# Rounding a weight matrix to -1, 0, 1 on GpSimd by way of an 8-bit integer tile (cross-attention and quantized FFN, eight cores)

## The chip, the cores and the metric

The kernel runs on the 8 cores of one Trainium2 chip. Every core does its own part and nothing is exchanged between them. The time is the device time of the slowest core in microseconds (us), as a median over runs.

## What is computed

One layer of cross-attention and one feed-forward layer, for a batch of 4 with 512 tokens of width 512. The attention has 32 heads of 16 and rotated positions. What bears on the change is the feed-forward layer, whose two weight matrices are used in a form with three values:

```python
def weight_quant(w):
    scale = 1.0 / jnp.maximum(jnp.mean(jnp.abs(w)), 1e-05)
    return jnp.clip(jnp.round(w * scale), -1.0, 1.0) / scale

h = bit_linear(rms_norm(x, gamma), w1)        # w1: 2048 x 512
h = jax.nn.gelu(h, approximate=False)
return bit_linear(h, w2)                      # w2: 512 x 2048
```

`bit_linear` also rounds its input to integers from -127 to 127, row by row. Both scales are means over a whole matrix, so no element can be rounded before the whole matrix is on the chip and has been summed.

## The kernel before

Two cores share a batch element: each takes 256 queries and all 512 keys. The program of each engine is written out by hand, in order, with semaphores between engines; nothing is moved by a scheduler. The order in the `with nc.Block()` part is the order in which each engine runs.

**Stages.** First come the projections of q, k and v, the rotation, and the splitting of q and k into bf16 parts (to about 56 us in the profiled run). Then the heads go through in eight groups of four (groups 0 to 7). For each group TensorE makes logits twice. `logits_a` (L436) makes them for the row maxima, which VectorE takes with `take_max` (L917, eight per group, two groups ahead of the rest); `split_high` and `split_low` (L927, L931) cut the eight maxima into two bf16 parts, and `turn_max` (L451) on TensorE turns them. ScalarE's `copy_max` (L733) copies these rows out; `logits_b` (L474) then makes the logits with the maximum subtracted; ScalarE's `exponent` (L747) follows, then `values` (L490) on TensorE, and ScalarE's `copy_out` (L739) copies the group's result. `logits_a` has two PSUM banks, so that each one waits until VectorE has taken the maximum from the one two before.

**After the last group** VectorE inverts the softmax sums and scales the outputs (`invert` L959, `scale` L963), masks and joins the last two groups (`mask_paired` L974, `join_outputs` L980, which needs the last `copy_out`), and divides by their sums (`scale_last` L986 and L989). TensorE projects the outputs of two blocks of 128 tokens, n = 0 and 1: `project_out` (L522) for three chunks of heads, `project_last` (L527) for the joined rest. `normalize(n)` (L995 to L1009) on VectorE then makes the integer input of the feed-forward layer; in the middle of it GpSimd computes two powers (`power(n)`, L1152 and L1155). `turn_q` and `copy_q` transpose the result, and the two layers with gelu between them follow.

**The weights.** Each matrix is 128 x 8192 fp32 in `w_raw` and goes through in eight pieces of 1024 columns; m is the matrix, c the piece, and pieces are also counted through, k = 8 m + c. ScalarE sums absolute values (L683, L693); TensorE and VectorE make the scale in groups 1 and 5 (`sum_weights` L507, `scale_weights` L942 and L943, semaphore `w_scaled`). On GpSimd, `round_piece` (L1134) multiplies a piece by the scale and adds 1.5 x 2^23 in place, which rounds it to an integer, and `whole_piece` (L1144) subtracts that number again and writes the integer as bf16 to `tern`. These integers lie between -2 and 2. They are brought to -1, 0, 1 by `cut_piece` (L950) on VectorE for pieces 0 to 9, and by `sign_piece` (L699) on ScalarE for pieces 10 to 15. Where VectorE makes its cuts stands in a table:

```python
CUTS = {(3, 3): (0,), (3, 5): (1,), (4, 3): (2,), (5, 3): (3,), (5, 5): (4,), (6, 7): (5, 6, 7)}
LAST_CUTS = 8, 9
```

A key is (group, maximum after which the cut stands); those of group 6 and the last two stand behind the maxima, the latter after `pick_rows`. ScalarE's six signs stand behind its last `copy_out` and ahead of `copy_q(0)`. On GpSimd, `power(0)` stands between `round_piece(1, 7)` and `whole_piece(1, 7)`.

`filler` is a bf16 tile of zeros, 128 x 512, which TensorE multiplies eleven times at the start and which nothing reads later. The tiles of the feed-forward layer lie in `w_raw`, so `normalize` waits until GpSimd has made 13 pieces.

Of the kernel before, what the change touches and what calls it, by code (L numbers as in the profile page):

```python
# [19 lines left out]
F32 = mybir.dt.float32  # L20
BF16 = mybir.dt.bfloat16
ALU = mybir.AluOpType
ACT = mybir.ActivationFunctionType
# [17 lines left out]
GROUPS = HEADS // GH  # L41
# [5 lines left out]
A_TILES = GH * QT  # L47
# [4 lines left out]
SUM_PIECE = 1024  # L52
SUM_PIECES = CH * HIDDEN // SUM_PIECE
# [5 lines left out]

CUTS = {(3, 3): (0,), (3, 5): (1,), (4, 3): (2,), (5, 3): (3,), (5, 5): (4,), (6, 7): (5, 6, 7)}  # L60

LAST_CUTS = 8, 9
VECTOR_CUTS, SIGNED = 10, 6
EARLY = 4
# [32 lines left out]
def build(nc, A):  # L97

    out_dram = nc.dram_tensor("out_dram", (OCH, 2 * GH, 2, HD, QUERIES), F32, kind="Internal").ap()
    with ExitStack() as ctx:  # L100
# [44 lines left out]


        early = Room(tern[:, :, :].rearrange("p m c -> p (m c)").bitcast(F32))
        wq = early.take(CH, DIM)
# [72 lines left out]
        pool_made = sem("pool_made")  # L221
        w_rounded, signs_made, cut_made = sem("w_rounded"), sem("signs_made"), sem("cut_made")

# [32 lines left out]
        with nc.Block() as block:  # L256
# [108 lines left out]
            def _(pe):  # L365
# [173 lines left out]
                def first_layer(n, part):  # L539

                    if n == 0 and part == 0:
                        pe.wait_ge(cut_made, SUM_PIECES)
                        pe.wait_ge(exp_done, KT * GROUPS)
                    pe.wait_ge(q_copied, n + 1)
                    if n > 0:
                        pe.wait_ge(gelu_done, QUARTERS * (n - 1) + part + 1)
                    w1 = tern[:, 0, :].rearrange("p (c n) -> p c n", c=CH)
                    for c in range(CH):
                        mm = pe.matmul(ps_b[part // 2][:, bass.ts(part % 2, QUARTER)], q_int_t[:, n, c, :], w1[:, c, bass.ts(part, QUARTER)],  # L549
                                       start=(c == 0), stop=(c == CH - 1))  # L550
                    mm.then_inc(h_done, 1)
# [15 lines left out]
                def second_layer(n, part):  # L567

                    if n == 0 and part == 0:
                        pe.wait_ge(cut_made, VECTOR_CUTS)  # L570
                        pe.wait_ge(signs_made, SIGNED)
                    if part == 0:
                        pe.wait_ge(x1_copied, n + 1)
                    pe.wait_ge(h_copied, QUARTERS * n + part + 1)
                    w2 = tern[:, 1, :].rearrange("p (c n) -> p c n", c=HCH)
                    for c in range(QUARTER // P * part, QUARTER // P * (part + 1)):
                        mm = pe.matmul(ps_a[n][:, :], h_int_t[:, n, c, :], w2[:, c, :], start=(c == 0), stop=(c == HCH - 1))  # L577
                    if part == QUARTERS - 1:
                        mm.then_inc(y_summed, 1)
# [96 lines left out]
            def _(act):  # L676
# [17 lines left out]

                def sign_piece(k):

                    act.wait_ge(pool_made, k + 1)
                    piece = tern[:, 1, bass.ts(k - SUM_PIECES, SUM_PIECE)]
                    act.activation(piece, piece, ACT.Sign).then_inc(signs_made, 1)  # L699

                def copy_xt(n):
# [113 lines left out]
                act.activation(table_warmer[:, 1:2], w_mean[:, 0:1], ACT.Gelu)  # L815
                for k in range(SIGNED):
                    sign_piece(VECTOR_CUTS + k)
                copy_q(0)
# [16 lines left out]
            def _(dve):  # L835
# [108 lines left out]

                def cut_piece(k):

                    m, c = divmod(k, SUM_PIECES)
                    dve.wait_ge(pool_made, k + 1)
                    piece = tern[:, m, bass.ts(c, SUM_PIECE)]
                    dve.tensor_scalar(piece, piece, 1.0, -1.0, ALU.min, ALU.max).then_inc(cut_made, 1)  # L950

                def cut_pieces(g, n):
                    for k in CUTS.get((g, n), ()):
                        cut_piece(k)

                def invert(c, t):
# [112 lines left out]
                for g in range(GROUPS):  # L1069
                    if g == TOTAL_GROUPS[0]:  # L1070
                        add_sums(0)
                    for n in range(A_TILES):
                        if g + 2 < GROUPS:
                            take_max(g + 2, n)
                        if g + 2 < GROUPS:
                            cut_pieces(g, n)
                        if n == 0 and g == TOTAL_GROUPS[1]:
# [6 lines left out]
                    if g == GROUPS - 3:  # L1084

                        for c in range(OCH - 1):
                            for t in range(QT):
                                invert(c, t)
                            scale(c)
                    if g + 2 >= GROUPS:  # L1090
                        cut_pieces(g, A_TILES - 1)
                pick_rows()
                for k in LAST_CUTS:
                    cut_piece(k)
                mask_paired()
# [15 lines left out]
            def _(pool):  # L1111
# [17 lines left out]
                def round_piece(m, c):  # L1129

                    if c == 0:
                        pool.wait_ge(w_scaled, m + 1)
                    piece = w_raw[:, m, bass.ts(c, SUM_PIECE)]
                    pool.tensor_scalar(piece, piece, w_scale[:, m:m + 1], ROUND, ALU.mult, ALU.add).then_inc(w_rounded, 1)  # L1134

                def whole_piece(m, c):
# [6 lines left out]
                    pool.wait_ge(w_rounded, SUM_PIECES * m + c + 1)  # L1143
                    pool.tensor_scalar(tern[:, m, bass.ts(c, SUM_PIECE)], w_raw[:, m, bass.ts(c, SUM_PIECE)], -ROUND, 1.0, ALU.add, ALU.mult).then_inc(pool_made, 1)  # L1144

# [116 lines left out]
```

## Time and profile before

| | us |
|---|---|
| median of 3 runs | 139.56 (138.44 to 141.4) |
| the profiled execution's own time | 141.25 |
| span of its slowest core, core 5, shown here | 139.3 |
| spans of its 8 cores | 134.5 to 139.3 |
| busy on core 5: TensorE, VectorE, ScalarE, GpSimd | 116.8, 106.7, 92.8, 68.6 |

The profile is of one execution on its slowest core. Each engine runs its instructions in order; a row gives start, duration and, in square brackets, how long the engine stood idle before it and what ended that. PE is TensorE, DVE VectorE, ACT ScalarE, POOL GpSimd, SPq the queue that issues DMAs. A `tern<-tern` row of L950 is a cut, one of L699 a sign.

### The profile page before, as it was taken

How to read it: one execution, taken by the hardware profiler on the slowest of the kernel's cores; microseconds unless marked ns; L12 is line 12 of the kernel's file. 1: busy time of each engine (PE TensorE's matmuls, PEld its weight loads, DVE VectorE, ACT ScalarE, POOL GpSimd, SP SyncE). 2: the span in 40 equal slices, each digit the busy share in tenths (PEclk: the TensorE clock that was granted, in tenths of full speed). 3: DMA queues.
4: the chain of work that ended last, by engine and by line, in shares of the span. 5: the costliest groups of instructions: out<-in, count | busy, mean ns of one | idle time of the engine just before them, and what ended most of it. 6: DMA issues, size and time to landing. Idle time of an engine off the chain costs nothing.

```text
span 139.3 us, 2092 instructions; the slowest of 8 cores (134.5 to 139.3 us)
## 1 busy us (share of the span) xinstructions
PE 116.8 (84%) x707; PEld 56.2 (40%) x707; DVE 106.7 (77%) x211; ACT 92.8 (67%) x132; POOL 68.6 (49%) x78
## 2 busy tenths in 40 slices
PE   6893799999948699989279988997999497989990
PEld 2252658666714213434024343443454042335440
DVE  1718767798887777887705989899999998999902
ACT  3591311283697899997496979875897946877340
POOL 4006600457636413039999724038999923139800
PEclk9999559999999959999856999999999999999999
DMA  3999889389948999907992645731110000000011
GB/s 39 269 314 313 284 113 189 91 167 261 259 70 281 329 273 334 255 6 188 384 365 82 112 60 141 274 109 45 43 37 5 0 0 2 0 0 2 0 75 75
DMA packets 11995, 20.36 MB, mean 146 GB/s; under 512 B 1432, under 2 KB 9240, under 8 KB 10960
## 3 DMA queue, kind: packets, MB, share of 16 engines
q1 hardware_dynamic: 11984, 20.23, 53.4%
q8 instruction: 5, 0.08, 0.3%
q14 instruction: 6, 0.05, 0.1%
HBM read 13.90 MB, written 1.31 MB: 109 GB/s over the span
## 4 chain that ended last, share of the span: by engine, by line
DVE 33%; PE 22%; SPq 19%; DMA 14%; issue 5%; ACT 3%; POOL 2%; POOLq 0%
SPq L264 9%; SPq L271 8%; DVE neg_max L917 6%; DMA x_in<-in_x 6%; DMA w_raw<-in_w 5%; DVE tern L950 5%; DMA q_t<-w_raw 4%; DVE sums_t L959 4%; PE ps_o L490 3%; PE ps_b L474 3%; PE ps_b L390 3%; PE ps_a L577 2%; PE ps_a L436 2%; PE ps_b L379 2%; SPq L293 2%
## 5 line engine op out<-in xcount | busy, mean ns | idle before, releaser
L917 DVE TENSOR_REDUCE neg_max<-ps_a 128x1 f32<-128x512 f32 x64 | 40.9, 684 | 12.7 <-PE ps_a L436 12.7
L747 ACT ACTIVATE weights<-ps_b 128x1024 f32<-128x1024 f32 x32 | 32.1, 1022 | 2.5 <-PE ps_b L474 1.9
L1134 POOL TENSOR_SCALAR w_raw<-w_raw,w_scale 128x1024 f32<-128x1024 f32 x16 | 19.1, 1194 | 15.8 <-DVE w_scale L943 15.8
L490 PE MATMUL ps_o<-weights,v 128*32 128x256 f32 x256 | 21.6, 415 | 3.9 <-ACT weights L747 3.6
L436 PE MATMUL ps_a<-k_t,q_t 96*128 96x512 bf16 x64 | 22.4, 410 | 2.5 <-DVE neg_max L917 1.4
L474 PE MATMUL ps_b<-q_t,k_t 104*128 104x256 bf16 x128 | 20.1, 282 | 2.7 <-ACT q_t L729 1.9
L1144 POOL TENSOR_SCALAR tern<-w_raw 128x1024 bf16<-128x1024 f32 x16 | 16.9, 1056 | 1.8 <-POOL w_raw L1134 0.7
L474 PEld LDWEIGHTS ps_b<-q_t,k_t 104*128 104x128 bf16 x128 | 11.4, 100 | 13.0 <-issue 7.4
L436 PEld LDWEIGHTS ps_a<-k_t,q_t 96*128 96x128 bf16 x64 | 6.0, 101 | 14.6 <-DVE neg_max L917 10.9
L390 PE MATMUL ps_b<-tern 128*128 128x256 f32 x32 | 9.9, 447 | 0.8 <-ACT tern L703 0.8
L490 PEld LDWEIGHTS ps_o<-weights,v 128*32 128x32 f32 x256 | 5.8, 112 | 11.7 <-ACT weights L747 5.9
L693 ACT ACTIVATE tern<-w_raw 128x1024 bf16<-128x1024 f32 x8 | 8.4, 1053 | 3.1 <-DMA w_raw<-in_w 3.1
L1119 POOL TENSOR_TENSOR w_raw<-w_raw 128x768 f32<-128x768 f32 x3 | 5.4, 1810 | 10.2 <-DVE w_raw L888 10.2
L888 DVE TENSOR_TENSOR w_raw<-ps_b,weights 64x512 f32<-64x512 f32 (+1 forms) x16 | 8.9, 555 | 0.2
L379 PE MATMUL ps_b<-tern 128*128 128x512 f32 x16 | 8.8, 678 | 0.0
L950 DVE TENSOR_SCALAR tern<-tern 128x1024 bf16<-128x1024 bf16 x10 | 8.5, 877 | 0.0
L683 ACT ACTIVATE tern<-w_raw 128x1024 bf16<-128x1024 f32 x8 | 8.4, 1051 | 0.1
L390 PEld LDWEIGHTS ps_b<-tern 128*128 128x128 f32 x32 | 7.1, 226 | 3.3 <-issue 2.2
L1127 POOL TENSOR_TENSOR w_raw<-w_raw 128x768 bf16<-128x768 f32 x3 | 4.9, 1643 | 6.9 <-ACT w_raw L722 6.9
L577 PE MATMUL ps_a<-tern,w_raw 128*128 128x512 bf16 x32 | 8.1, 379 | 0.0
L549 PE MATMUL ps_b<-tern,w_raw 128*128 128x512 bf16 x32 | 7.4, 379 | 0.8 <-ACT w_raw L752 0.8
L699 ACT ACTIVATE tern<-tern 128x1024 bf16<-128x1024 bf16 x6 | 5.9, 1044 | 3.1 <-POOL tern L1144 3.1
(142 smaller groups left out, 180.7 us busy)
## 6 DMA issues: line engine op xcount, KB each, us to landing
w_raw<-in_w SPq DMA_DIRECT2D x7, 1024.0 KB, 9.1
k_t<-w_raw SPq DMA_DIRECT2D x24, 128.0 KB, 5.2
q_t<-w_raw SPq DMA_DIRECT2D x24, 64.0 KB, 5.0
tern<-in_wq SPq DMA_DIRECT2D x1, 1024.0 KB, 10.1
w_raw<-in_w SPq DMA_DIRECT2D x2, 512.0 KB, 7.1
out_dram<-o_sb SPq DMA_DIRECT2D x6, 128.0 KB, 2.5
wout<-in_wout SPq DMA_DIRECT2D x1, 768.0 KB, 4.6
tern<-in_wk SPq DMA_DIRECT2D x1, 512.0 KB, 5.2
```

Of the source, the lines that this page charges most:

```text
L264: sp.dma_start(k_t[term_rows(term), 2 * c:2 * c + 2, :, :].rearrange("d g h t -> d (g h) t"), parts[:, c % 2, part, 0:KEYS]).then_inc(qk_l ...
L271: sp.dma_start(q_t[term_rows(term), 2 * c:2 * c + 2, :, :].rearrange("d g h t -> d (g h) t"), parts[:, c % 2, part, KEYS:SPAN]).then_inc(q ...
L379: mm = pe.matmul(ps_b[c % 2][:, 0:KEYS], wk[:, cc, bass.ts(c, P)], ctx_t[:, cc, :], start=(cc == 0), stop=(cc == CCH - 1))
L390: mm = pe.matmul(ps_b[c % 2][:, KEYS:SPAN], wq[:, cc, bass.ts(c, P)], x_t[:, cc, :], start=(cc == 0), stop=(cc == CH - 1))
L436: pe.matmul(ps_a[k % 2][:, :], q_t[0:ROWS, g % SLOTS, h, bass.ts(t, P)], k_t[0:ROWS, g % SLOTS, h, :], start=True, stop=True).then_inc(a_d ...
L474: mm = pe.matmul(ps_b[k % 2][:, bass.ts(h, QUERIES)], k_t[0:ROWS + MROWS, g % SLOTS, h, bass.ts(kt, P)], q_t[0:ROWS + MROWS, g % SLOTS, h, ...
L490: mm = pe.matmul(ps_o[bass.ts(h, 32), 0:QUERIES], columns[:, at:at + 2 * HD], weights[:, kt, bass.ts(h, QUERIES)], start=(kt == 0), stop=( ...
L747: act.activation(weights[:, kt, :], ps_b[kt % 2][:, :], ACT.Exp, scale=SCALE).then_inc(exp_done, 1)
L917: dve.tensor_reduce(neg_max[:, g, n:n + 1], ps_a[k % 2][:, :], AX.X, ALU.max, negate=True).then_inc(a_taken, 1)
L950: dve.tensor_scalar(piece, piece, 1.0, -1.0, ALU.min, ALU.max).then_inc(cut_made, 1)
L1134: pool.tensor_scalar(piece, piece, w_scale[:, m:m + 1], ROUND, ALU.mult, ALU.add).then_inc(w_rounded, 1)
L1144: pool.tensor_scalar(tern[:, m, bass.ts(c, SUM_PIECE)], w_raw[:, m, bass.ts(c, SUM_PIECE)], -ROUND, 1.0, ALU.add, ALU.mult).then_inc(pool_ ...
```

## The change

GpSimd's first pass multiplies by the scale, takes the larger of that and -1, and writes 8-bit integers to a tile that lies on `filler`; the second takes the smaller of that and 1 and writes bf16 to `tern`. The conversion to the 8-bit integer does the rounding. All sixteen pieces of both matrices go this way. There is one 8-bit tile, so each first pass has a new wait for the second pass of the piece before. VectorE's ten cuts and ScalarE's six signs are gone, and the layers wait for `pool_made` alone.

```diff
+I8 = mybir.dt.int8
-CUTS = {(3, 3): (0,), (3, 5): (1,), (4, 3): (2,), (5, 3): (3,), (5, 5): (4,), (6, 7): (5, 6, 7)}
-LAST_CUTS = 8, 9
+        clipped = filler[:, :].bitcast(I8)
...
 def first_layer(n, part):
-                        pe.wait_ge(cut_made, SUM_PIECES)
+                        pe.wait_ge(pool_made, SUM_PIECES)
...
 def second_layer(n, part):
-                        pe.wait_ge(cut_made, VECTOR_CUTS)
-                        pe.wait_ge(signs_made, SIGNED)
+                        pe.wait_ge(pool_made, 2 * SUM_PIECES)
...
-                for k in range(SIGNED):
-                    sign_piece(VECTOR_CUTS + k)
...
-                        if g + 2 < GROUPS:
-                            cut_pieces(g, n)
...
-                    if g + 2 >= GROUPS:
-                        cut_pieces(g, A_TILES - 1)
                 pick_rows()
-                for k in LAST_CUTS:
-                    cut_piece(k)
...
 def round_piece(m, c):
                     if c == 0:
                         pool.wait_ge(w_scaled, m + 1)
-                    piece = w_raw[:, m, bass.ts(c, SUM_PIECE)]
-                    pool.tensor_scalar(piece, piece, w_scale[:, m:m + 1], ROUND, ALU.mult, ALU.add).then_inc(w_rounded, 1)
+                    if m + c > 0:
+                        pool.wait_ge(pool_made, SUM_PIECES * m + c)
+                    pool.tensor_scalar(clipped, w_raw[:, m, bass.ts(c, SUM_PIECE)], w_scale[:, m:m + 1], -1.0, ALU.mult, ALU.max).then_inc(w_rounded, 1)
...
 def whole_piece(m, c):
                     pool.wait_ge(w_rounded, SUM_PIECES * m + c + 1)
-                    pool.tensor_scalar(tern[:, m, bass.ts(c, SUM_PIECE)], w_raw[:, m, bass.ts(c, SUM_PIECE)], -ROUND, 1.0, ALU.add, ALU.mult).then_inc(pool_made, 1)
+                    pool.tensor_scalar(tern[:, m, bass.ts(c, SUM_PIECE)], clipped, 1.0, None, ALU.min).then_inc(pool_made, 1)
```

On VectorE, from the scale of the second matrix (L943) to the join, the program before reads:

```order
L943 RECIPROCAL w_scale<-w_mean 128x1
L917 TENSOR_REDUCE neg_max<-ps_a 128x1
L950 TENSOR_SCALAR tern<-tern 128x1024
L917 TENSOR_REDUCE neg_max<-ps_a 128x1 x2
L927 CAST neg_parts<-neg_max 128x4x2
L931 TENSOR_TENSOR neg_parts<-neg_max,neg_parts 128x4x2
...
L950 TENSOR_SCALAR tern<-tern 128x1024 x3
L968 TENSOR_REDUCE own_rows<-row_picks 128x2
L950 TENSOR_SCALAR tern<-tern 128x1024 x2
L974 TENSOR_SCALAR o_last<-o_sb,own_rows 128x256
```

Here is the same place in the program after, whose line numbers are lower by 10 at the start of the piece and by 21 at its end (L907 is `take_max`, L921 `split_low`, L953 `mask_paired`):

```order
L933 RECIPROCAL w_scale<-w_mean 128x1
L907 TENSOR_REDUCE neg_max<-ps_a 128x1 x3
L917 CAST neg_parts<-neg_max 128x4x2
L921 TENSOR_TENSOR neg_parts<-neg_max,neg_parts 128x4x2
...
L947 TENSOR_REDUCE own_rows<-row_picks 128x2
L953 TENSOR_SCALAR o_last<-o_sb,own_rows 128x256
```

One cut is gone ahead of the split of the last maxima and five ahead of the mask; the rest keeps its order.

On GpSimd, the last pieces of the second matrix before, with what each waits for:

```order
L1134 TENSOR_SCALAR w_raw<-w_raw,w_scale 128x1024
L1144 TENSOR_SCALAR tern<-w_raw 128x1024 [waits w_rounded]
L1134 TENSOR_SCALAR w_raw<-w_raw,w_scale 128x1024
L1152 TENSOR_TENSOR w_raw<-w_raw,minus_half 128x1 [waits power_ready]
L1155 TENSOR_SCALAR w_raw<-w_raw 128x1 [waits powered]
L1144 TENSOR_SCALAR tern<-w_raw 128x1024 [waits w_rounded]
```

And the same place after, where L1108 is the first pass, L1118 the second, L1126 and L1129 the two powers:

```order
L1108 TENSOR_SCALAR filler<-w_raw,w_scale 128x1024 [waits pool_made]
L1118 TENSOR_SCALAR tern<-filler 128x1024 [waits w_rounded]
L1108 TENSOR_SCALAR filler<-w_raw,w_scale 128x1024 [waits pool_made]
L1126 TENSOR_TENSOR w_raw<-w_raw,minus_half 128x1 [waits power_ready]
L1129 TENSOR_SCALAR w_raw<-w_raw 128x1 [waits powered]
L1118 TENSOR_SCALAR tern<-filler 128x1024 [waits w_rounded]
```

Nothing moves on GpSimd: as many passes stand in the same order, with other types and one more wait each.

## Rows read from the trace of the kernel before

**Rows 1.** The page: the chain that ended last, by line.

```profile
SPq L264 9%; SPq L271 8%; DVE neg_max L917 6%; DMA x_in<-in_x 6%; DMA w_raw<-in_w 5%; DVE tern L950 5%; DMA q_t<-w_raw 4%; DVE sums_t L959 4%; PE ps_o L490 3%; PE ps_b L474 3%; PE ps_b L390 3%; PE ps_a L577 2%; PE ps_a L436 2%; PE ps_b L379 2%; SPq L293 2%
```

**Rows 2.** The page's groups: busy us, mean ns; then idle before and releaser.

```profile
L1134 POOL TENSOR_SCALAR w_raw<-w_raw,w_scale 128x1024 f32<-128x1024 f32 x16 | 19.1, 1194 | 15.8 <-DVE w_scale L943 15.8
...
L1144 POOL TENSOR_SCALAR tern<-w_raw 128x1024 bf16<-128x1024 f32 x16 | 16.9, 1056 | 1.8 <-POOL w_raw L1134 0.7
...
L1119 POOL TENSOR_TENSOR w_raw<-w_raw 128x768 f32<-128x768 f32 x3 | 5.4, 1810 | 10.2 <-DVE w_raw L888 10.2
...
L950 DVE TENSOR_SCALAR tern<-tern 128x1024 bf16<-128x1024 bf16 x10 | 8.5, 877 | 0.0
```

**Rows 3.** The waits of TensorE, 75 to 117 us: total, times, longest.

```profile
PE ps_a L527 <- DVE o_last L989: 1.2, 1, 1.2
PE ps_t L451 <- DVE neg_parts L931: 1.0, 1, 1.0
PE ps_a L436 <- DVE neg_max L917: 0.8, 3, 0.3
PE ps_a L522 <- DVE o_t L963: 0.6, 1, 0.6
```

**Rows 4.** The timeline of TensorE: start us, duration us, instruction, idle before.

```profile
96.78 0.28 PE L451 MATMUL ps_t<-ident_bf,neg_parts 128*8 128x128 bf16 x2 [0.96 <-DVE neg_parts L931]
...
109.11 1.13 PE L522 MATMUL ps_a<-wout,o_t 128*128 128x512 f32 x2 [0.61 <-DVE o_t L963]
111.47 1.13 PE L527 MATMUL ps_a<-wout_last,o_last 128*128 128x512 f32 x2 [1.24 <-DVE o_last L989]
```

**Rows 5.** The timeline of VectorE from 91 us: cuts, split, join, `normalize`.

```profile
91.15 0.42 DVE L950 TENSOR_SCALAR tern<-tern 128x1024 bf16<-128x1024 bf16 x1
...
93.31 1.00 DVE L950 TENSOR_SCALAR tern<-tern 128x1024 bf16<-128x1024 bf16 x1
...
95.75 0.98 DVE L931 TENSOR_TENSOR neg_parts<-neg_max,neg_parts 128x8 bf16<-128x8 f32 x1
...
101.38 2.77 DVE L950 TENSOR_SCALAR tern<-tern 128x1024 bf16<-128x1024 bf16 x3
...
104.13 1.52 DVE L950 TENSOR_SCALAR tern<-tern 128x1024 bf16<-128x1024 bf16 x2
...
108.97 1.25 DVE L980 SCALAR_TENSOR_TENSOR o_last<-o_sb,own_rows,o_last 128x256 f32<-128x256 f32 x1
...
111.13 0.29 DVE L989 TENSOR_TENSOR o_last<-o_last,inv_last 128x128 f32<-128x128 f32 x1
...
115.22 0.21 DVE L1003 TENSOR_SCALAR w_raw<-w_raw 128x1 f32<-128x1 f32 x1
```

**Rows 6.** The timeline of ScalarE: the last `copy_out` and the last sign.

```profile
106.22 0.39 ACT L739 ACTIVATE o_sb<-ps_o 128x256 f32<-128x256 f32 x1 [0.76 <-PE ps_o L490]
...
115.98 1.06 ACT L699 ACTIVATE tern<-tern 128x1024 bf16<-128x1024 bf16 x1 [3.13 <-POOL tern L1144]
```

**Rows 7.** The timeline of GpSimd: three passes of matrix 0, then matrix 1 and `power(0)`.

```profile
63.57 1.12 POOL L1134 TENSOR_SCALAR w_raw<-w_raw,w_scale 128x1024 f32<-128x1024 f32 x1
64.77 1.04 POOL L1144 TENSOR_SCALAR tern<-w_raw 128x1024 bf16<-128x1024 f32 x1
65.79 1.12 POOL L1134 TENSOR_SCALAR w_raw<-w_raw,w_scale 128x1024 f32<-128x1024 f32 x1
...
92.91 1.12 POOL L1134 TENSOR_SCALAR w_raw<-w_raw,w_scale 128x1024 f32<-128x1024 f32 x1 [7.88 <-DVE w_scale L943]
...
109.94 1.27 POOL L1134 TENSOR_SCALAR w_raw<-w_raw,w_scale 128x1024 f32<-128x1024 f32 x1
113.89 0.56 POOL L1152 TENSOR_TENSOR w_raw<-w_raw,minus_half 128x1 f32<-128x1 f32 x1 [2.68 <-DVE w_raw L998]
114.55 0.27 POOL L1155 TENSOR_SCALAR w_raw<-w_raw 128x1 f32<-128x1 f32 x1
114.90 1.04 POOL L1144 TENSOR_SCALAR tern<-w_raw 128x1024 bf16<-128x1024 f32 x1
```

More of the change, by code:

```diff
@@ L58 @@
 TOTAL_GROUPS = (1, 5)
-CUTS = {(3, 3): (0,), (3, 5): (1,), (4, 3): (2,), (5, 3): (3,), (5, 5): (4,), (6, 7): (5, 6, 7)}
-LAST_CUTS = 8, 9
-VECTOR_CUTS, SIGNED = 10, 6
 EARLY = 4
@@ L221, in build @@
         pool_made = sem("pool_made")
-        w_rounded, signs_made, cut_made = sem("w_rounded"), sem("signs_made"), sem("cut_made")
+        w_rounded = sem("w_rounded")
         selector_made, first_selector, selectors, v_ones = sem("selector_made"), sem("first_selector"), sem("selectors"), sem("v_ones")
@@ L693, in sum_second @@
                     act.activation(junk[:, 0:SUM_PIECE], w_raw[:, 1, bass.ts(c, SUM_PIECE)], ACT.Abs, accum_out=w_sums2[:, c:c + 1]).then_inc(w_summed2, 1)
[L695 to L699, printed above, removed]
                 def copy_xt(n):
@@ L943, in scale_weights @@
                     dve.reciprocal(w_scale[:, m:m + 1], w_mean[:, m:m + 1]).then_inc(w_scaled, 1)
[L945 to L953, printed above, removed]
-                        cut_piece(k)
                 def invert(c, t):
@@ L1089, in _ @@
                             scale(c)
-                    if g + 2 >= GROUPS:
-                        cut_pieces(g, A_TILES - 1)
                 pick_rows()
-                for k in LAST_CUTS:
-                    cut_piece(k)
                 mask_paired()
```

## The prediction

> **What bounds the kernel now.** I read the page's chain first. The cuts on VectorE (L950) are 5% of the chain that ended last [rows 1], about 7 of 139.3 us, while the ten of them are busy for 8.5 us [rows 2]. So most of their time lies where VectorE is being waited for, and the signs of ScalarE do not stand in the chain at all. The chain names the engine that was last, not what is gained without it; for that I went to the waits of TensorE, which runs nearly without a break from 75 us on. From there to 117 us it waits for VectorE six times, 3.6 us in all [rows 3]. Those waits are what a lighter VectorE can give back, since behind each of them TensorE's own work is next in line. Three stand at the maxima (0.8 us together), one at the turned maxima of the last group (0.96 us), one at the last scaled chunk (0.61 us) and one at the last projection of block 0 (1.24 us) [rows 3, 4].
>
> VectorE's rows show the cuts just ahead of these places: one of 1.00 us ahead of the split at 95.75, and five from 101.38 to 105.65 ahead of the mask, the last inverses and the join at 108.97 [rows 5]. A cut that meets nothing takes 0.42 us, the mean is 0.88 us [rows 2, 5]; the longer ones lie on passes of GpSimd.
>
> GpSimd, last, is idle for 7.88 us ahead of the second matrix and for 2.68 us ahead of `power(0)` [rows 7]. The second idle stretch is the reserve that the change can use up.
>
> **The change part by part.** All times below are those of the profiled execution, core 5.
>
> *The four cuts inside the groups 3 to 5, ahead of the second scale.* They cost 8.5 - 1.00 - 2.77 - 1.52 = 3.2 us of VectorE [rows 2, 5], but TensorE waited for maxima only 0.8 us there [rows 3]; ScalarE's exponentials and sums fill much of the rest. The bounds are 0 (the next wait takes over) and 3.2 us. I take 0.7, nearest to the waits.
>
> *The cut at 93.31.* Without it the last two maxima and the split come about 0.9 us earlier. The split took 0.98 us where GpSimd was in a pass, and may hit a pass again. TensorE's transposes, which waited 0.96 us for it [rows 4], are then next behind TensorE's own matmuls. I take 0.9; the bounds are 0 (the split just misses one pass and waits for the next) and 0.96.
>
> *The five cuts from 101.38 on.* 4.29 us of VectorE go [rows 5]. The join would then be reached at 108.97 - 4.29 = 104.68, but it needs the last `copy_out`, which ends at 106.61 [rows 6]: from here on ScalarE is late, not VectorE. From the join's start to `project_last(0)` there are 111.47 - 108.97 = 2.50 us, so by VectorE's path the projection could start at 106.61 + 2.50 = 109.1. By TensorE's path it starts when its two waits are gone, at 111.47 - 0.61 - 1.24 = 109.62 [rows 4]. TensorE's is the later one, the gain is 1.85 us, and VectorE has 0.5 us to spare. The join already carries a meeting with GpSimd (1.25 us), the product L989 took 0.29 us without one [rows 5]. If L989 meets a pass of 1.12 us [rows 7], the projection slips by up to 0.6 us, and the gain is 1.25. I take 1.7.
>
> The Trainium skill ("SBUF — State Buffer", practical consequences under the engine ports) says that a VectorE instruction with two SBUF inputs waits for the whole of a GpSimd instruction that reads SBUF, where that came first. The split and the join at 0.98 and 1.25 us agree with it, L989 at 0.29 us met none. By that rule alone this term would be 1.25 and the sum about 0.45 us smaller.
>
> *ScalarE's six signs.* They are gone; the last one ended at 117.04 [rows 6]. What follows there, `copy_q(0)`, waits for `turn_q(0)` on TensorE, which is behind `project_last(1)`; I cost the removal at nothing. ScalarE only becomes free earlier.
>
> *The waits on TensorE for the finished weights.* They fall on a count of GpSimd's that is complete before them: the last pass ends at 115.94 [rows 7], and the second layer stands behind the whole first layer of both blocks on TensorE. Nothing.
>
> *GpSimd's passes.* As many as before, in the same order. No row here shows a pass with an 8-bit side. The nearest rows: 1.12 us for 1024 columns fp32 to fp32, 1.04 for fp32 to bf16 [rows 7], so that a narrower output did not cost more; a far row, a two-input instruction, took 1810 ns for 768 columns [rows 2], which makes 2.41 us for 1024. I take 1.12 and 1.04, the same operation of the same shape, as before; the ends are 0.95 (as much again saved by the narrower side) and 2.41.
>
> The Trainium skill ("GPSIMD Engine Reference", section 3.1) gives a one-input body of up to two operations about one element per cycle and partition, and names no type; by it both passes would stay as they are and the sum too. No run so far shows that for 8 bits.
>
> *The new wait.* A second pass that waits for its first starts 0.08 us after it (63.57 + 1.12 = 64.69, start 64.77), while the next first pass, which waited for nothing, starts 0.02 us before the end of the second [rows 7]. With a wait there too, a pair takes 2.32 us instead of 2.22, and 0.7 us are added up to the last first pass of matrix 1. Behind it on GpSimd stands `power(0)`, for which `normalize(0)` waits.
>
> *Is GpSimd ready in time?* The second matrix starts at 92.91 - 0.7 = 92.2, and its last first pass ends at 92.2 + 7 x 2.32 + 1.12 = 109.6; with 0.3 for meetings with VectorE (without the cuts there are fewer than before, when this end came at 111.21 [rows 7]), 109.9. `power(0)` is asked for at 113.89 - 3.3 = 110.6. So there are 0.7 us to spare, and 0.4 more because the powers ended at 114.82 and VectorE used them at 115.22 [rows 5, 7]. The idle 2.68 us shrink to about 0.7. Fifteen passes stand ahead, so d us more per pass cost 15 d - 1.1 us. The overlap of the last second pass with `normalize(0)` stays what it was, both having moved together.
>
> **The sum.** 0.7 + 0.9 + 1.7 = 3.3 us. From `project_last(0)` on everything is the same work. The profiled execution would take 141.25 - 3.3 = 137.95. It lies 1.7 us above the median of the three runs, so against the median 139.56 - 3.3 = 136.3 us, 2.4% less. About 2%, 2.8 us, is what a measurement of this kernel can tell from no change.
>
> **The rivals.**
>
> *Hidden: GpSimd becomes the bound.* If the 8-bit passes take 0.1 to 0.25 us more each, or meet VectorE more, `power(0)` comes 0.4 to 2.7 us late by 15 d - 1.1, and the gain is 0.6 to 2.9 us; or the waits at the maxima and the split come back under other names, which leaves 1.85 or less. For it: the reserve is only 1.1 us, and first passes did grow to 1.27 us where they met VectorE [rows 7]. Against it: the meetings were with the cuts, which go. Time about 138.2.
>
> *Slower: the conversion from 8 bits runs at the price of the far row.* If the second pass takes 2.41 us, a pair takes 1.12 + 0.08 + 2.41 + 0.08 = 3.69 us and the last first pass ends 7 x (3.69 - 2.32) = 9.6 us later; less the 1.1 in reserve, `power(0)` and all behind it come 8.5 us late. Net of the gain 8.5 - 3.3 = 5.2 us slower: 144.8. The point from which it decides is d = 0.29 us per pass (15 d - 1.1 = 3.3), passes of about 1.4 us; over 2% slower from d = 0.48. For it: nothing in the trace shows such a pass. Against it: bf16 was no dearer than fp32.
>
> *More is hidden behind the cuts.* If the groups 3 to 5 give 1.5 us and no meeting follows, the gain is 1.5 + 0.96 + 1.85 = 4.3: 135.3. This belongs to the forecast's own range, 135 to 137.6.
>
> **How the numbers follow.** The forecast has 0.62: 0.48 with more than 2.8 us gained, 0.14 with less, since its middle is only 0.5 us beyond that line. The hidden gain has 0.23, all within 2%. The slow passes have 0.15: 0.14 beyond 2%, 0.01 short of it. Together faster 0.48, within 2% 0.38, slower 0.14. The range begins at 134.6, 0.7 us below the largest gain, for the scatter of the median, and ends at 141.2: that takes in the hidden gain, passes with d up to about 0.4, and the upper one of the runs before, and leaves out little more than the slow passes.
>
> **What would show it right or wrong.** Right: first and second passes of 1.0 to 1.15 us, pairs 2.3 us apart; TensorE's waits for L989, L931 and the last scaled chunk gone or below 0.3 us; the join waiting for the last `copy_out`; GpSimd idle for 0.3 to 1.2 us ahead of `power(0)`; from `project_last(0)` to the end as many us as before, 139.3 - 111.47 = 27.8. Wrong: passes of 1.4 us or more; `normalize(0)` waiting for the powers; `project_last(0)` still waiting over 1 us for VectorE; or the groups 3 to 5 no shorter, with TensorE waiting for ScalarE instead.

## The result and the profile after

The changed kernel takes 196.56 us (median of 4 runs, 196.25 to 198.23), against 140.01 us (138.44 to 141.4) for the kernel before: a ratio of 1.41, interval 1.395 to 1.428. The forecast was 136.3 us. Since in some runs one half of the chip runs at a lower clock and takes longer (in the longest run of the kernel before, 146.35 us, two cores of one half had 0.80 and 0.82), the times of the experiments are medians of the undisturbed runs alone: for the kernel before 139.48 us beside e1 to e4, 139.57 (a single run) beside e8 to e11 and 139.81 beside e12 to e14, with a ratio and an interval where there were enough of them.

The chain that ended last, by line, on the page of the changed kernel. Where VectorE's maxima and the DMA queue stood before [rows 1], there now stand GpSimd's two passes, L1108 and L1118, with 52% of 194.8 us:

```profile
POOL filler L1108 31%; POOL tern L1118 21%; PE ps_b L389 4%; DMA x_in<-in_x 4%; PE ps_a L435 4%; DVE neg_max L907 3%; PE ps_b L548 3%; PE ps_b L378 3%; PE ps_b L473 2%; PE ps_a L575 2%; PE ps_t L403 2%; PE ps_o L489 2%; DVE w_raw L1005 1%; PE ps_o L403 1%; DVE w_raw L1007 1%
```

The timeline of GpSimd in the changed kernel, on its slowest core (start, duration, instruction): the first two passes, the last of matrix 0 and the bias, the start and the end of matrix 1, and one pass of the hidden layer's rounding, whose operations the change left alone.

```profile
60.52 3.70 POOL L1108 TENSOR_SCALAR filler<-w_raw,w_scale 128x1024 int8<-128x1024 f32 x1 [9.23 <-DVE w_scale L933]
64.41 2.78 POOL L1118 TENSOR_SCALAR tern<-filler 128x1024 bf16<-128x1024 int8 x1 [0.18 <-POOL filler L1108]
...
111.05 2.77 POOL L1118 TENSOR_SCALAR tern<-filler 128x1024 bf16<-128x1024 int8 x1
113.79 2.48 POOL L1122 TENSOR_TENSOR x_in<-x_in,bias 128x512 f32<-128x512 f32 x2
116.26 3.71 POOL L1108 TENSOR_SCALAR filler<-w_raw,w_scale 128x1024 int8<-128x1024 f32 x1
...
163.23 3.71 POOL L1108 TENSOR_SCALAR filler<-w_raw,w_scale 128x1024 int8<-128x1024 f32 x1
166.90 0.57 POOL L1126 TENSOR_TENSOR w_raw<-w_raw,minus_half 128x1 f32<-128x1 f32 x1
...
181.40 0.69 POOL L1135 TENSOR_SCALAR w_raw<-w_raw 128x512 f32<-128x512 f32 x1
```

The first pass takes 3.71 us where it took 1.12, the second 2.77 where it took 1.04 [rows 7], and there is no idle time ahead of `power(0)` any more. GpSimd works from 60.5 to 167 us with no gap above 0.2 us. Three waits on it hold the rest up (waits of the changed kernel: total us, times, longest):

```profile
PE ps_a L514 <- POOL x_in L1122: 20.7, 1, 20.7
DVE w_raw L974 <- POOL tern L1118: 20.4, 1, 20.4
DVE w_raw L982 <- POOL w_raw L1129: 15.6, 1, 15.6
```

TensorE waits 20.7 us for the bias, which stands behind matrix 0 on GpSimd, and with it waits most of the last two groups of heads. VectorE then waits 20.4 us at the start of `normalize(0)` for the thirteenth piece, and 15.6 us in its middle for the powers behind the last first pass. Matrix 1 starts at 116.26 us instead of 92.91, 23.4 us late; its passes up to the last first one take 166.94 - 116.26 = 50.7 us instead of 18.3; and the 2.7 us of idle time ahead of the powers are used up. 23.4 + 32.4 - 2.7 = 53.1 us, and `power(0)` is 166.90 - 113.89 = 53.0 us late.

From `power(0)` to the end it is 27.9 us instead of 25.4. Two stretches of the changed kernel, by windows (length; busy us of PE, PEld, DVE, ACT, POOL; then granted clock, DMA share, GB/s):

```profile
146.00:167.00 21.00, 0.00 (x0) 0.00 (x0) 2.38 (x5) 0.00 (x0) 20.46 (x8) 0.50 0.00 0
167.00:175.00 8.00, 4.47 (x14) 1.76 (x15) 6.03 (x16) 2.51 (x5) 4.35 (x5) 0.50 0.00 1
```

and the stretch of the kernel before that answers to the second:

```profile
113.90:121.00 7.10, 6.04 (x24) 2.35 (x24) 6.51 (x18) 4.17 (x7) 2.67 (x5) 1.00 0.01 1
```

TensorE's next work and the first twelve matmuls of the first layer, by its timeline in the changed kernel:

```profile
169.75 0.61 PE L535 MATMUL ps_t<-ident_bf,w_raw 128*128 128x128 bf16 x4 [36.06 <-DVE w_raw L988]
171.14 5.28 PE L548 MATMUL ps_b<-tern,w_raw 128*128 128x512 bf16 x12 [0.78 <-ACT w_raw L744]
```

and the same twelve in the kernel before:

```profile
117.92 2.75 PE L549 MATMUL ps_b<-tern,w_raw 128*128 128x512 bf16 x12 [0.78 <-ACT w_raw L752]
```

TensorE stood idle for 36 us, the granted clock was 0.50 (1.2 GHz) in the last 21 of them, and it was still 0.50 when the first layer began; before, that layer began at 1.00 (2.4 GHz). The twelve matmuls take 5.28 us instead of 2.75, and that is the 2.5 us. 53.0 + 2.5 = 55.5 us is the whole difference of the two spans, 194.8 and 139.3.

The slow passes hold VectorE up for a part of their length only. Two products of two SBUF inputs on VectorE, from its timeline in the changed kernel:

```profile
127.38 0.85 DVE L968 TENSOR_TENSOR o_last<-o_last,inv_last 128x128 f32<-128x128 f32 x1
...
129.13 0.29 DVE L968 TENSOR_TENSOR o_last<-o_last,inv_last 128x128 f32<-128x128 f32 x1
```

and the GpSimd pass that both lie in:

```profile
127.04 2.77 POOL L1118 TENSOR_SCALAR tern<-filler 128x1024 bf16<-128x1024 int8 x1
```

The first product begins 0.34 us into the pass and ends 1.19 us into it; the second begins at 2.09 and takes the 0.29 us that it takes without a meeting. So the rule of the Trainium skill that the prediction cites, that such an instruction waits for the whole of GpSimd's, does not hold for these passes. On all eight cores, the splits, scalings and products that began 1.1 us or more into a slow pass took 0.20, 0.42 and 0.29 us, their shortest times.

### The profile page after: what moved, and what is told of

The parts are those of the page before. It is cut to its first block, busy times and chain, and to the rows that moved or that the text cites. A ratio compares the mean times of both kernels' runs of the same rounds, so it can differ in the third digit from the quotient of the medians.

```text
span 194.8 us, 2076 instructions; the slowest of 8 cores (190.5 to 194.8 us)
## 1 busy us (share of the span) xinstructions
PE 120.7 (62%) x707; PEld 57.4 (29%) x707; DVE 98.8 (51%) x201; ACT 87.1 (45%) x126; POOL 136.8 (70%) x78
## 4 chain that ended last, share of the span: by engine, by line
POOL 54%; PE 24%; DVE 11%; DMA 4%; issue 4%; ACT 2%; SPq 1%; POOLq 0%; DVEq 0%; ACTq 0%
POOL filler L1108 31%; POOL tern L1118 21%; PE ps_b L389 4%; DMA x_in<-in_x 4%; PE ps_a L435 4%; DVE neg_max L907 3%; PE ps_b L548 3%; PE ps_b L378 3%; PE ps_b L473 2%; PE ps_a L575 2%; PE ps_t L403 2%; PE ps_o L489 2%; DVE w_raw L1005 1%; PE ps_o L403 1%; DVE w_raw L1007 1%
## 5 line engine op out<-in xcount | busy, mean ns | idle before, releaser
L1108 POOL TENSOR_SCALAR filler<-w_raw,w_scale 128x1024 int8<-128x1024 f32 x16 | 59.6, 3725 | 10.6 <-DVE w_scale L933 9.2
L907 DVE TENSOR_REDUCE neg_max<-ps_a 128x1 f32<-128x512 f32 x64 | 41.2, 685 | 12.9 <-PE ps_a L435 12.5
L1118 POOL TENSOR_SCALAR tern<-filler 128x1024 bf16<-128x1024 int8 x16 | 44.4, 2773 | 1.5 <-POOL filler L1108 0.3
L535 PE MATMUL ps_t<-ident_bf,w_raw 128*128 128x128 bf16 x4 | 0.6, 308 | 36.1 <-DVE w_raw L988 36.1
L473 PE MATMUL ps_b<-q_t,k_t 104*128 104x256 bf16 x128 | 20.9, 291 | 2.2 <-ACT q_t L721 1.9
L744 ACT ACTIVATE w_raw<-ps_t 128x512 bf16<-128x512 bf16 x1 | 0.6, 598 | 43.6 <-PE ps_t L535 43.6
L514 PE MATMUL ps_a<-x_in,ident 128*128 128x512 f32 x4 | 3.1, 860 | 20.7 <-POOL x_in L1122 20.7
L953 DVE TENSOR_SCALAR o_last<-o_sb,own_rows 128x256 f32<-128x256 f32 x1 | 0.4, 353 | 23.4 <-ACT o_sb L731 23.4
L974 DVE BATCH_NORM_STATS2 w_raw<-ps_a 128x6 f32<-128x512 f32 x2 | 1.4, 694 | 20.4 <-POOL tern L1118 20.4
L548 PE MATMUL ps_b<-tern,w_raw 128*128 128x512 bf16 x32 | 10.1, 474 | 0.8 <-ACT w_raw L744 0.8
L1135 POOL TENSOR_SCALAR w_raw<-w_raw 128x512 f32<-128x512 f32 x5 | 4.2, 840 | 8.1 <-DVE w_raw L1001 8.0
```

The costliest lines, as they stand in the source:

```text
L473: mm = pe.matmul(ps_b[k % 2][:, bass.ts(h, QUERIES)], k_t[0:ROWS + MROWS, g % SLOTS, h, bass.ts(kt, P)], q_t[0:ROWS + MROWS, g % SLOTS, h, ...
L907: dve.tensor_reduce(neg_max[:, g, n:n + 1], ps_a[k % 2][:, :], AX.X, ALU.max, negate=True).then_inc(a_taken, 1)
L1108: pool.tensor_scalar(clipped, w_raw[:, m, bass.ts(c, SUM_PIECE)], w_scale[:, m:m + 1], -1.0, ALU.mult, ALU.max).then_inc(w_rounded, 1)
L1118: pool.tensor_scalar(tern[:, m, bass.ts(c, SUM_PIECE)], clipped, 1.0, None, ALU.min).then_inc(pool_made, 1)
```

## The experiments

Two theories stood at first. **8-bit**: a GpSimd pass with an 8-bit side is slow; the slow rival of the prediction was of this kind. **Operation**: what is slow is max and min, which GpSimd did not do before. Beside them, **integer**: any conversion between fp32 and an integer type. The passes differ from before in type and in operation at once, so the first runs change one of the two.

### The same operations on fp32 (e1_fp32)

```diff
-pool.tensor_scalar(clipped, w_raw[:, m, bass.ts(c, SUM_PIECE)], w_scale[:, m:m + 1], -1.0, ALU.mult, ALU.max)
+piece = w_raw[:, m, bass.ts(c, SUM_PIECE)]
+pool.tensor_scalar(piece, piece, w_scale[:, m:m + 1], -1.0, ALU.mult, ALU.max)
...
-pool.tensor_scalar(tern[:, m, bass.ts(c, SUM_PIECE)], clipped, 1.0, None, ALU.min)
+pool.tensor_scalar(tern[:, m, bass.ts(c, SUM_PIECE)], piece, 1.0, None, ALU.min)
```

> The changed kernel with the same operations (times the scale, larger of that and -1; smaller of that and 1), the same waits and order, but the tile between the passes is fp32, in place in w_raw. The rounding is left out. Theory 8-bit (an 8-bit side makes a GpSimd pass slow) and theory integer (any conversion between fp32 and an integer type does): passes of 1.0 to 1.15 us, pairs 2.3 us apart, and the gain that was forecast, 136 to 137.5 us. Theory operation (max and min are what is slow): first passes of 3.7, second ones of 2.8 us, and 195 to 198 us.

Measured: 197.04 us against 139.48, ratio 1.41 (1.394 to 1.429). The groups by line of its GpSimd (busy us, mean ns):

```profile
L1108 POOL TENSOR_SCALAR w_raw<-w_raw,w_scale 128x1024 f32<-128x1024 f32 x16 | 59.3, 3708 | 10.7 <-DVE w_scale L933 9.3
L1118 POOL TENSOR_SCALAR tern<-w_raw 128x1024 bf16<-128x1024 f32 x16 | 44.4, 2773 | 1.5 <-POOL w_raw L1108 0.3
```

No 8-bit and no integer side is left, and both passes are as slow as in the change. The whole loss is in the operations.

### The 8-bit tile with the old operations (e2_int8_add, e11_int8_timed)

```diff
-pool.tensor_scalar(clipped, ..., w_scale[:, m:m + 1], -1.0, ALU.mult, ALU.max)
+pool.tensor_scalar(clipped, ..., w_scale[:, m:m + 1], 0.0, ALU.mult, ALU.add)
-pool.tensor_scalar(tern[...], clipped, 1.0, None, ALU.min)
+pool.tensor_scalar(tern[...], clipped, 0.0, 1.0, ALU.add, ALU.mult)
```

> The changed kernel with the 8-bit tile, but the passes multiply and add 0, and add 0 and multiply by 1, as the old ones did; the clip to -1, 0, 1 is left out. Theory 8-bit and theory integer: passes stay at 3.7 and 2.8 us, 195 to 198 us. Theory operation: 1.0 to 1.15 us and 136 to 138 us.

A single run took 135.17 us. The groups by line:

```profile
L1108 POOL TENSOR_SCALAR filler<-w_raw,w_scale 128x1024 int8<-128x1024 f32 x16 | 18.2, 1138 | 17.4 <-DVE w_scale L933 16.1
L1118 POOL TENSOR_SCALAR tern<-filler 128x1024 bf16<-128x1024 int8 x16 | 16.9, 1055 | 1.5 <-POOL filler L1108 0.3
```

With 8 bits between, the passes cost what fp32 did (1194 and 1056 ns [rows 2]). Theory 8-bit and theory integer fall.

> The kernel of e2_int8_add again, now timed: the 8-bit tile, the new wait, no cuts, no clip. The sum of the prediction was for such passes: 0.97 to 0.985 of the kernel before by its 3.3 us; the one run so far lay lower, 135.17 against a median of 141.56, 0.955. The difference to e8_cuts_gone is the price of the new wait: 0 to 0.7 us if the reserve ahead of the powers holds.

The same kernel, timed in four runs: 136.8 us against 139.57, 0.98. It is 1.2 us faster than e8_cuts_gone below, which lacks the new wait; the expectation had the wait as a price of 0 to 0.7 us.

### 32-bit and 16-bit integers (e3_int32, e4_int16)

```diff
-        clipped = filler[:, :].bitcast(I8)
+        clipped = w_raw[:, m, bass.ts(c, SUM_PIECE)].bitcast(I32)
```

> The changed kernel, whole, with a 32-bit integer tile in place in w_raw in place of the 8-bit one. Theory 8-bit: passes of 1.0 to 1.15 us and 136 to 137.5 us, a version that beats both kernels. Theory integer: passes of 2.8 us and more, 165 us and more. Theory operation: 195 to 198 us.

197.92 us, ratio 1.42 (1.399 to 1.439), passes of 3710 and 2774 ns.

> The changed kernel, whole, with a 16-bit integer tile that lies on the consumed half of the piece before in w_raw (the first piece of all stays fp32 and isn't rounded). Theory 8-bit: passes of 1.0 to 1.15 us and 136 to 138 us. Theory integer: passes near 3.7 and 2.8 us, 195 us. A cost that grows as the type gets narrower would lie between this and the 32-bit run.

196.17 us in a single run, passes of 3720 and 2785 ns. Width plays no part: 3.71 and 2.77 us at 8, 16 and 32 bits and in fp32.

### The cuts and signs gone, the passes as before (e8_cuts_gone)

```diff
-                            cut_pieces(g, n)
-                for k in LAST_CUTS:
-                    cut_piece(k)
-                    sign_piece(VECTOR_CUTS + k)
-                        pe.wait_ge(cut_made, SUM_PIECES)
+                        pe.wait_ge(pool_made, SUM_PIECES)
```

> The kernel before with its own two passes on GpSimd, but VectorE's ten cuts and ScalarE's six signs are left out, so that values of -2 and 2 stay in the weights. This is the part of the change that the prediction priced at 3.3 us, without the new wait. If the terms were right: 0.96 to 0.985 of the kernel before, and TensorE's waits for L931, the scaled chunk and the last projection together below 1 us on the slowest core. If the gain is hidden elsewhere: 0.99 to 1.0.

138.04 us against 139.57, 0.989. The removal alone is worth 1.5 us by these medians, about half of the 3.3 that the prediction gave it. TensorE's waits for the scaled chunk and the last projection fell from 1.85 to 0.34 us, but the one for the split of the last maxima stayed. From TensorE's timeline in this run, the transposes that need that split, and the last projection:

```profile
94.31 0.28 PE L451 MATMUL ps_t<-ident_bf,neg_parts 128*8 128x128 bf16 x2 [0.95 <-DVE neg_parts L928]
...
107.21 1.12 PE L527 MATMUL ps_a<-wout_last,o_last 128*128 128x512 f32 x2 [0.34 <-DVE o_last L986]
```

### Clip by saturation (e9_saturate)

If max and min were what is slow, multiplications and additions alone would do. The conversion to the 8-bit integer is to stop at -128 and 127, and adding and removing 1.5 x 2^30 rounds to multiples of 128.

```diff
+pool.tensor_scalar(clipped, ..., w_scale[:, m:m + 1], 129.0 / 128.0, ALU.mult, ALU.mult)
+pool.tensor_scalar(tern[...], clipped, 128.0 * ROUND, -128.0 * ROUND, ALU.add, ALU.add)
-dve.tensor_scalar(w_mean..., 1.0 / (DIM * HIDDEN), 1e-5, ALU.mult, ALU.max)
+dve.tensor_scalar(w_mean..., 1.0 / (DIM * HIDDEN * 128), 1e-5 / 128, ALU.mult, ALU.max)
```

> A version of the change with multiplications and additions alone on GpSimd: the first pass multiplies by 129 / mean and lets the conversion to the 8-bit integer stop at -128 and 127; the second adds 1.5 x 2^30 and takes it away again, which rounds to -128, 0 or 128; the mean that the later scales use is divided by 128. If max and min are what was slow and the conversion saturates, passes of 1.0 to 1.15 us and 0.955 to 0.98 of the kernel before. If 8 bits cost anything when values reach the ends, longer first passes, each 0.1 us more worth 1.5 us behind a small reserve.

169.33 us against 139.57. A miss, and the most instructive one:

```profile
L1118 POOL TENSOR_SCALAR tern<-filler 128x1024 bf16<-128x1024 int8 x16 | 58.1, 3633 | 1.5 <-POOL filler L1108 0.3
L1108 POOL TENSOR_SCALAR filler<-w_raw,w_scale 128x1024 int8<-128x1024 f32 x16 | 17.9, 1120 | 11.4 <-DVE w_scale L933 10.0
```

Two multiplications take 1.12 us, two additions 3.63. The theory that max and min are slow falls as well: what counts is the pair of operations in one instruction.

### Two lists of prices (e10_menu, e14_menu2)

Each piece of the first matrix goes through with another pair.

```diff
+elif c == 3:
+    first = pool.tensor_scalar(clipped, source, scale, None, ALU.mult)
+elif c == 4:
+    second = pool.tensor_scalar(to, clipped, 1.0, -1.0, ALU.min, ALU.max)
...
```

> The kernel of the 8-bit run with multiply and add, where the pieces 1 to 7 of the first matrix each go through with another pair of operations, so that one trace prices them: first passes times the scale and max, times and min, times alone, max and then times, two constants with times and max, two halves with times and max, times and minus; second passes min, max, times, min and then max, plus, halves with min, plain copy. The weights are not the reference's. If max and min are slow as operations: every pass that holds one takes 2.7 us or more, others 1.0 to 1.15, and two of them in a pass more than one. If it is the form with one operation: times alone, plus alone are slow too. If the cost is a fixed one per instruction: halves take as long as whole passes; if it is per column, half.

The timeline of its GpSimd; the lines stand for times and max, min alone, times alone, max and times, min and then max, the first of two halves of 512 columns with times and max, the first of two halves with min, times and minus, and a plain copy:

```profile
64.42 3.71 POOL L1113 TENSOR_SCALAR filler<-w_raw,w_scale 128x1024 int8<-128x1024 f32 x1
68.21 2.78 POOL L1141 TENSOR_SCALAR tern<-filler 128x1024 bf16<-128x1024 int8 x1
...
77.75 2.86 POOL L1117 TENSOR_SCALAR filler<-w_raw,w_scale 128x1024 int8<-128x1024 f32 x1
...
83.58 3.71 POOL L1119 TENSOR_SCALAR filler<-w_raw,w_scale 128x1024 int8<-128x1024 f32 x1
87.37 1.04 POOL L1147 TENSOR_SCALAR tern<-filler 128x1024 bf16<-128x1024 int8 x1
...
95.12 2.00 POOL L1123 TENSOR_SCALAR filler<-w_raw,w_scale 128x512 int8<-128x512 f32 x1
99.19 1.50 POOL L1151 TENSOR_SCALAR tern<-filler 128x512 bf16<-128x512 int8 x1
...
102.24 3.72 POOL L1126 TENSOR_SCALAR filler<-w_raw,w_scale 128x1024 int8<-128x1024 f32 x1
106.02 1.04 POOL L1154 CAST tern<-filler 128x1024 bf16<-128x1024 int8 x1
```

Min alone is slow, min followed by max is fast; times alone is slow, times followed by plus is fast. The cost is per column: (3.71 - 2.00) / 512 = 3.3 ns for a slow pair and (2.78 - 1.50) / 512 = 2.5 ns for one operation, against (1.12 - 0.69) / 512 = 0.84 ns for times and plus.

> A second list of prices, as e10_menu, with 8-bit integers between; the weights are not the reference's. First passes: add 0 and times, minus 0 and times, max and min, times and times, plus and plus, min and min, plus and max; second passes: max and min, add and max, min and times, minus and times, times and add, min and add, min and min. If a fixed set of pairs is fast: max and min, times with plus in either order, times twice at 1.0 to 1.15 us, and all pairs of one arithmetic operation and one bound at 3.4 to 3.7 us, as well as plus twice. If only the pairs seen fast so far are: max and min in this order slow, too.

The timeline of its GpSimd; the lines are plus and times (fast), max and then min, minus and times, plus twice:

```profile
63.63 1.12 POOL L1113 TENSOR_SCALAR filler<-w_raw,w_scale 128x1024 int8<-128x1024 f32 x1
64.83 3.65 POOL L1140 TENSOR_SCALAR tern<-filler 128x1024 bf16<-128x1024 int8 x1
68.59 3.73 POOL L1115 TENSOR_SCALAR filler<-w_raw,w_scale 128x1024 int8<-128x1024 f32 x1
...
88.64 3.71 POOL L1121 TENSOR_SCALAR filler<-w_raw,w_scale 128x1024 int8<-128x1024 f32 x1
```

The same two bounds in the other order, max and then min, take 3.65 us. Why these pairs and no others are fast, no run here shows. Both lists and the runs above, for 1024 columns (most of the slow pairs stand for one instruction of one profile):

| operations in one GpSimd instruction | us |
|---|---|
| times and plus; plus and times; times and times; min and then max; plain copy | 1.04 to 1.12 |
| one operation alone: times, plus, min or max | 2.77 to 2.86 |
| times with max, min or minus; plus with max; min with plus, times or min; max with times or min; minus with times; plus twice | 3.63 to 3.73 |

### The change with both bounds in one pass (e12_min_max, e13_int32_no_wait)

```diff
-pool.tensor_scalar(clipped, ..., w_scale[:, m:m + 1], -1.0, ALU.mult, ALU.max)
+pool.tensor_scalar(clipped, ..., w_scale[:, m:m + 1], 0.0, ALU.mult, ALU.add)
-pool.tensor_scalar(tern[...], clipped, 1.0, None, ALU.min)
+pool.tensor_scalar(tern[...], clipped, 1.0, -1.0, ALU.min, ALU.max)
```

> The change, whole, with the two bounds moved to one pass: the first pass multiplies by the scale and adds 0 on its way to the 8-bit integer, the second takes the smaller of that and 1 and then the larger of that and -1. Both pairs took 1.0 to 1.15 us in the runs before. If the cost goes by the pair of operations: passes of 1.12 and 1.04 us, and the time of e11_int8_timed, 0.955 to 0.98 of the kernel before: a version that beats both. If values that are really cut cost more than those in e10_menu: a second pass over 1.5 us and a loss.

136.38 us, ratio 0.979 (0.963 to 0.996): far below the changed kernel, and about 2% below the kernel before by an interval that reaches down to 0.4%, with passes of 1143 and 1044 ns. Its rows on VectorE, the second scale, the split of the last maxima, and the join:

```profile
89.24 0.17 DVE L933 RECIPROCAL w_scale<-w_mean 128x1 f32<-128x1 f32 x1
...
91.32 0.54 DVE L917 CAST neg_parts<-neg_max 128x8 bf16<-128x8 f32 x1
91.90 0.20 DVE L921 TENSOR_TENSOR neg_parts<-neg_max,neg_parts 128x8 bf16<-128x8 f32 x1
...
102.41 0.62 DVE L959 SCALAR_TENSOR_TENSOR o_last<-o_sb,own_rows,o_last 128x256 f32<-128x256 f32 x1 [0.64 <-ACT o_sb L731]
```

on TensorE, the projection of the joined rest:

```profile
105.34 1.12 PE L526 MATMUL ps_a<-wout_last,o_last 128*128 128x512 f32 x2 [0.21 <-DVE o_last L968]
```

and on GpSimd, the passes beside the split, and the last first pass with the first power:

```profile
90.78 1.04 POOL L1118 TENSOR_SCALAR tern<-filler 128x1024 bf16<-128x1024 int8 x1 [0.15 <-POOL filler L1108]
91.92 1.14 POOL L1108 TENSOR_SCALAR filler<-w_raw,w_scale 128x1024 int8<-128x1024 f32 x1
...
106.37 1.12 POOL L1108 TENSOR_SCALAR filler<-w_raw,w_scale 128x1024 int8<-128x1024 f32 x1
107.76 0.56 POOL L1126 TENSOR_TENSOR w_raw<-w_raw,minus_half 128x1 f32<-128x1 f32 x1 [0.27 <-DVE w_raw L977]
```

> As e12_min_max, but the integers are 32 bits wide and lie in place in w_raw, so that the new wait of each first pass for the second pass ahead of it is not needed and is gone. Pairs 2.22 instead of 2.33 us apart. If the wait costs something behind the powers: up to 0.7 us faster than e12_min_max. If the reserve ahead of the powers covers it, as the prediction had it: the same within 0.3 us.

137.78 us, ratio 0.988 (0.982 to 0.994). Neither expectation held: without the wait it is 1.4 us above e12_min_max by the medians, as e8_cuts_gone is 1.2 above e11_int8_timed. The profile shows a place for it. The timeline of VectorE in e13, the two halves of the split:

```profile
93.31 0.89 DVE L916 CAST neg_parts<-neg_max 128x8 bf16<-128x8 f32 x1
94.24 1.06 DVE L920 TENSOR_TENSOR neg_parts<-neg_max,neg_parts 128x8 bf16<-128x8 f32 x1
```

the timeline of GpSimd in e13, the passes beside them:

```profile
93.13 1.04 POOL L1115 TENSOR_SCALAR tern<-w_raw 128x1024 bf16<-128x1024 int32 x1 [0.51 <-POOL w_raw L1105]
94.14 1.12 POOL L1105 TENSOR_SCALAR w_raw<-w_raw,w_scale 128x1024 int32<-128x1024 f32 x1
```

and the timeline of TensorE in e13, the transposes that need the split:

```profile
95.36 0.28 PE L449 MATMUL ps_t<-ident_bf,neg_parts 128*8 128x128 bf16 x2 [0.94 <-DVE neg_parts L920]
```

The split's first half ends with GpSimd's second pass. In e13 the next pass has started 0.10 us before the split's second half (94.14 and 94.24), which takes 1.06 us. In e12 the new wait holds the next pass to 91.92, 0.02 us behind that half (91.90), which takes 0.20. TensorE's wait for it is 0.94 us in e13 and gone in e12. The same is seen on all eight cores of two profiles of each kind: 1.06 or 1.07 us and a wait of 0.94 or 0.95 in e8 and e13, which lack the new wait, 0.19 or 0.20 us and no wait in e11 and e12, which have it. The operations differ within each kind, so it is not they; but the runs with the wait have 8 bits between the passes and those without it 32, so a run that opens the gap alone is still missing.

## Why the prediction was wrong

**The step that failed** is the price of GpSimd's passes: "I take 1.12 and 1.04, the same operation of the same shape, as before; the ends are 0.95 ... and 2.41". It was not the same operation. I priced the type, which was new and cost nothing, and let the operations pass, which were new as well and cost 2.59 and 1.73 us per pass. Both measured values lie outside the ends that I had set.

The trace of before held a row that prices a single operation, and I did not use it. From its groups by line (busy us, mean ns), a one-operation pass (times 1) over 128 columns and a two-operation pass over one:

```profile
L1171 POOL TENSOR_SCALAR ident_bf<-ident 128x128 bf16<-128x128 f32 x1 | 0.5, 549 | 0.1
...
L1155 POOL TENSOR_SCALAR w_raw<-w_raw 128x1 f32<-128x1 f32 x2 | 0.5, 264 | 0.2
```

(549 - 264) / 127 = 2.24 ns per column makes 2.6 us for 1024, as an estimate from these two rows; the second pass took 2.77. For the pair of times and max no row of before gave a price.

The rule that I set beside this step, of the Trainium skill ("GPSIMD Engine Reference", section 3.1), one element per cycle for bodies of up to two operations, holds here for the pairs and the copy in the table's first line alone. With the 1.2 GHz of that page's section 1, as an estimate, 0.84, 2.5 and 3.3 ns per column are 1, 3 and 4 cycles.

**The slow rival** named the second pass, 2.41 us, and blamed 8 bits. The cause was another, both passes were slow, and its 144.8 us came from a chain that was too short: it let matrix 1 start at its scale. With passes this long matrix 0 holds GpSimd until 113.8, and the bias and matrix 1 with it, which is 23.4 of the 53.0 us. The formula 15 d - 1.1 gives 31.3 us for d = (2.59 + 1.73) / 2 = 2.16, against the 32.4 - 2.7 = 29.7 us that the passes of matrix 1 cost beyond the idle time; it came within 1.6 us for matrix 1 and knew nothing of matrix 0.

**What was right** shows where the passes have their old price, in e12_min_max. From VectorE's timeline of before, the reciprocal of the second scale, from which the first item counts:

```profile
92.64 0.16 DVE L943 RECIPROCAL w_scale<-w_mean 128x1 f32<-128x1 f32 x1
```

- The cut ahead of the split and the five behind it, 0.9 + 1.7 = 2.6 us. From the scale's reciprocal to the projection of the joined rest there were 111.47 - 92.64 = 18.83 us; in e12 there are 105.34 - 89.24 = 16.10, 2.7 us less. This stretch hardly differs between the cores: over all eight, 18.83 to 18.87 us before, 17.02 to 17.05 in e8 and e13, 15.95 to 16.10 in e11 and e12. So 1.8 us come with the cuts gone and 1.0 more in the runs with the new wait. The 1.7 for the five cuts is near the 1.8; the 0.9 for the split is seen with the wait alone, which the prediction had down as a possible cost. That this term came out was luck.
- From the projection of the joined rest to the end, 27.8 us were forecast as before; on all cores of these four runs there are 27.7 to 27.9.
- The join waits for `copy_out`, 0.64 us, and the projection for VectorE 0.21 us instead of 1.24.
- The cuts inside the groups, 0.7 us: TensorE's waits for the maxima, 0.8 us before, are no longer listed in e12 between 68 and 115 us. What they are worth is not shown, since the spans differ more from core to core ahead of these groups.
- GpSimd's reserve: forecast as an idle of about 0.7 us ahead of `power(0)`, measured 0.27. VectorE did not wait for the powers.
- The sum: e12 is 0.979 (0.963 to 0.996) of the kernel before, the forecast was 0.976. Without the wait, in e8 and e13, it is 0.989 and 0.988, so a part of this agreement is the same luck.
- The new wait was priced at up to 0.7 us of GpSimd, hidden. Its pairs are 2.36 us apart (91.92 to 94.28) against 2.22 in e13, forecast 2.32, but in these runs the wait looks like a gain: it opens a gap in which VectorE gets its turn. The lower bound of the split's term ("the split just misses one pass and waits for the next") is what e8 and e13 show, which lack the wait. The 1.0 us of the stretch above and TensorE's wait of 0.94 us agree with it; that the gap is the cause, and not the 8 bits that go with it, is likely but not shown by a run of its own.

The signs of ScalarE: in e12 `copy_q(0)` waits for TensorE, as the prediction had it. No run removed the signs alone.

## What to carry to other kernels

When a change swaps the operation of an instruction as well as its type, look for a row that has the new operation, however small its tile, and take its cost per column from there; a row with the same shape and another operation is no price. On GpSimd, pick the pairs: times with plus, times twice, min and then max ran at 1.04 to 1.12 us per 1024 columns, and a single operation was made faster by adding a harmless second one (times 1 and plus 0 instead of times alone). And follow a slow engine back through everything that it does earlier in the program: 23 of the 53 us here came from the first matrix, which the prediction had left out.

## What the runs showed that I had not expected

- A GpSimd `tensor_scalar` instruction over 1024 columns with one operation takes 2.5 times as long as one with a fitting pair (2.77 against 1.04 to 1.12 us), and the order in a pair counts: min and then max 1.04, max and then min 3.65 us.
- Conversion to and from 8, 16 and 32-bit integers cost GpSimd nothing that shows (8 and 32 bits with both kinds of pairs, 16 bits with the operations of the change alone).
- With a wait of some 0.1 us between GpSimd's passes a short VectorE instruction got in that otherwise stood for a whole pass (0.20 against 1.06 us), and a pass of 2.77 or 3.71 us held VectorE no longer than its first 1.1 us.
- After 36 us in which TensorE did nothing, the granted clock stood at 0.50 as the first layer began, and that layer's first twelve matmuls took 5.28 us instead of 2.75.
